# Attention and ternary FFN layer, one core: batch 0 made ahead of the weights, one staging area for three matrices, bf16 maxima, new orders

**Profile.** One profiled execution on the slowest core, in us unless ns is written; L12 is line 12 of the kernel. 1 busy time (PEld: TensorE's weight loads), 2 busy tenths in 40 slices (PEclk: granted clock), 3 DMA queues, 4 the chain that ended last, 5 costly groups with the idle time before them and its releaser, 6 DMA issues.

```text
span 1680.4 us, 26220 instructions
## 1 busy us (share of the span) xinstructions
PE 1503.2 (89%) x8571; PEld 665.5 (40%) x8666; DVE 1383.0 (82%) x2466; ACT 1077.9 (64%) x1765; POOL 838.6 (50%) x587
## 2 busy tenths in 40 slices
PE   0167799999999999999999999999999999999984
PEld 0021244444344444444444444444434444444433
DVE  3256898988989988988988988898888998888851
ACT  7116367666677667666677666766667766666662
POOL 2211254566554545556565455556655444545454
PEclk9757899999999999999999999999999999999997
DMA  6443132332332333332322222333322233333000
GB/s 250 122 57 54 31 57 64 64 63 39 57 61 51 57 56 64 64 64 55 44 61 53 55 56 60 64 64 63 44 57 56 52 55 54 64 51 52 13 7 13
DMA packets 79717, 99.49 MB, mean 59 GB/s; under 512 B 9440, under 2 KB 59872, under 8 KB 78560
## 3 DMA queue, kind: packets, MB, share of 16 engines
q1 hardware_dynamic: 79584, 97.82, 29.8%
HBM read 38.80 MB, written 8.39 MB: 28 GB/s over the span
## 4 chain that ended last, share of the span: by engine, by line
PE 71%; DVE 13%; ACT 6%; issue 4%; SPq 2%; DMA 2%; POOL 1%; DVEq 0%; POOLq 0%; ACTq 0%
PE pv L434 13%; PE s L419 13%; PE s L393 12%; PE ring L464 12%; PE ring L509 6%; PE ring L370 5%; ACT region L653 3%; PE ring L443 2%; SPq L291 2%; PE ring L475 2%; ACT y_last L698 2%; PE ring L381 2%; PE ring L496 2%; DVE h_res L929 1%; DVE maxima L899 1%
## 5 line engine op out<-in xcount | busy, mean ns | idle before, releaser
L899 DVE TENSOR_REDUCE maxima<-s 128x1 f32<-128x512 f32 x1024 | 661.1, 684 | 129.6 <-PE s L393 124.6
L653 ACT ACTIVATE region<-s 128x512 f32<-128x512 f32 x1024 | 567.0, 598 | 137.2 <-PE s L419 131.3
L1116 POOL TENSOR_TENSOR region<-region 128x512 f32<-128x512 f32 x192 | 259.9, 1354 | 422.7 <-DVE region L973 412.4
L393 PE MATMUL s<-region 96*128 96x512 bf16 x1024 | 374.4, 390 | 49.0 <-DMA region<-parts 41.2
L419 PE MATMUL s<-region 97*128 97x512 bf16 x1024 | 351.7, 384 | 10.2 <-ACT region L653 9.5
L434 PE MATMUL pv<-region,v_ext 128*32 128x512 f32 x2048 | 276.0, 612 | 0.0
L1117 POOL TENSOR_TENSOR region<-region 128x512 f32<-128x512 f32 x192 | 244.7, 1274 | 0.0
L393 PEld LDWEIGHTS s<-region 96*128 96x128 bf16 x1024 | 94.6, 97 | 257.1 <-DVE maxima L899 103.6
L419 PEld LDWEIGHTS s<-region 97*128 97x128 bf16 x1024 | 97.8, 98 | 219.3 <-ACT region L653 119.6
L669 ACT ACTIVATE region<-ring 128x512 f32<-128x512 f32 x128 | 72.7, 593 | 124.0 <-PE ring L475 124.0
L1114 POOL TENSOR_TENSOR region<-region 128x1024 f32<-128x1024 f32 x64 | 149.3, 2355 | 2.5
(11 more groups left out here) (108 smaller groups left out, 1891.2 us busy)
## 6 DMA issues: line engine op xcount, KB each, us to landing
region<-parts SPq DMA_DIRECT2D x768, 64.0 KB
x_in<-in_x SPq DMA_DIRECT2D x32, 256.0 KB, 3.7
c_in<-in_ctx SPq DMA_DIRECT2D x32, 256.0 KB, 4.4
x_res<-in_x SPq DMA_DIRECT2D x32, 256.0 KB, 2.9
out<-o_sb SPq DMA_DIRECT2D x32, 256.0 KB, 3.1
region<-in_wg_t SPq DMA_DIRECT2D x2, 2048.0 KB, 9.7
region<-in_wu_t SPq DMA_DIRECT2D x2, 2048.0 KB, 12.7
region<-in_wd_t SPq DMA_DIRECT2D x1, 2048.0 KB, 11.4
```

The lines of the kernel that those rows point to most:

```text
L393: pe.matmul(s1[p][:, :], q_stack[k][0:STACK, h, 128 * c:128 * (c + 1)], k_stack[k][0:STACK, h, :], start=True, stop=True).then_inc(s1_full ...
L653: act.activation(probs[:, n % 8, :], s2[n % 2][:, :], ACT.Exp, scale=SCALE).then_inc(exp_done, 1)
L899: dve.reduce_max(maxima[:, c, h:h + 1], s1[p][:, :], AXX).then_inc(s1_max[p], 1)
L1116: pool.tensor_tensor(o[:, :, 0, :], a[:, :, 0, :], a[:, :, 1, :], ALU.add)
```

**Starting point.**

| | before |
|---|---|
| time, median of 3 runs | 1683.28 us (1680.85 to 1684.06) |
| profiled execution | 1682.25 us, span 1680.4 us |
| PE matmul busy | 1503.2 us (89%) |
| DVE busy | 1383.0 us (82%) |
| ACT busy | 1077.9 us (64%) |
| POOL busy | 838.6 us (50%) |
| chain that ended last, by engine | PE 71%, DVE 13%, ACT 6%, issue 4%, the rest 6% |

**Task.**

```python
q, k, v = Wq @ layernorm(x) + bq, Wk @ ctx + bk, Wv @ ctx + bv    # 8 heads of 16 channels
q, k = rope(q), rope(k)                                            # half of each head's channels
x = x + Wo @ (softmax(q.T @ k / 4) @ v) + bo                       # scores: 512 x 512 per head
h = layernorm(x)                                                   # over the 512
gate, up = bitlinear(h, w_gate), bitlinear(h, w_up)                # 512 -> 2048
x = x + bitlinear(fwht(silu(gate) * up), w_down)                   # 2048 -> 512
# bitlinear: activations to 8 bit by their row's maximum,
# weights to -1, 0, 1 by the mean of |w| over the whole matrix
```

**Patch.** Activations of batch 0, with the constants that its projections need, are loaded first. The gate matrix follows on ACT's queue, once batch 0's inputs are there, and all three matrices are staged in the same place: three quarters in region[1], the last quarter in `y_last`. A matrix is loaded half by half once the matrix before it has been made ternary there, by waits in SyncE's list. Gate and up are cut into 4 pieces each, down stays at 8, and all pieces stand as calls in the steps' lists, where they act for batch 0 only; the readers and writers of region[1] and `y_last` in the first batch's FFN wait for the pieces. The row of ones in the k stacks is set by DVE in place of POOL. Row maxima are stored as bf16 and transposed with a bf16 identity into a bf16 view of the bank. The lists of all five engines and the order of users of the three shared PSUM banks (RING) are new. The core of the diff (the lists are shown in part):

```diff
-RING = {"v": 0, "wo": 2, "y0": 3, "zT2": 3, "mT": 1, "y1": 3, "zT3": 3, "y2": 3, "y3": 3, "xqT": 2, "gate0": 2,
-        "up0": 2, "gate1": 2, "up1": 2, "gate2": 2, "up2": 2, "gate3": 2, "up3": 2, "rope": -1, "turn": -1, "pass":
-        -1, "yT0": 3, "yT1": 3, "down": 3, "zT0": 2, "zT1": 2}
+RING = {"zT0": 3, "zT1": 3, "v": 0, "y0": 3, "wo": 2, "y1": 3, "mT": 1, "zT2": 3, "zT3": 3, "y2": 3, "y3": 3,
+        "xqT": 2, "gate0": 2, "up0": 2, "gate1": 2, "up1": 2, "gate2": 2, "up2": 2, "gate3": 2, "up3": 2, "rope":
+        -1, "turn": -1, "pass": -1, "yT0": 3, "yT1": 3, "down": 3}
 NRING = 3
 BANK = {name: i % NRING for i, name in enumerate(RING)}
-PIECES = (2, 2, 8)
+PIECES = (4, 4, 8)
 UPTO = [sum(PIECES[:i]) for i in range(4)]
-FIRST, LAST = -3, B + 4
+FIRST, LAST = -3, B + 5
...
-        maxima = sb("maxima", [128, KC, NH], F32)
+        maxima = sb("maxima", [128, KC, NH], BF16)
...
-        staging, weights = (region[0], region[1], region[1]), (wg, wu, wd)
+        weights = (wg, wu, wd)
         def piece(i, j, w):
             n = 8192 // PIECES[i]
             return w[:, n * j:n * (j + 1)]
         def staged(i, j):
-            if i == 2 and j >= 6:
-                return y_last[:, 1024 * (j - 6):1024 * (j - 5)]
-            return piece(i, j, staging[i])
+            n = 8192 // PIECES[i]
+            if n * j >= 6144:
+                return y_last[:, n * j - 6144:n * (j + 1) - 6144]
+            return region[1][:, n * j:n * (j + 1)]
...
+        def load_half(engine, i, h):
+            src, n = ((wg_t, HC), (wu_t, HC), (wd_t, IC))[i]
+            v = src.rearrange("(c p) n -> p c n", p=128)
+            dst = region[1][:, :].rearrange("p (c n) -> p c n", c=n)
+            half = slice(0, n // 2)
+            if h == 1:
+                half, rest = slice(n // 2, 3 * n // 4), slice(3 * n // 4, n)
+                engine.dma_start(y_last[:, :].rearrange("p (c n) -> p c n", c=n // 4), v[:, rest, :]) \
+                      .then_inc(w_in[i][h], 16)
+            engine.dma_start(dst[:, half, :], v[:, half, :]).then_inc(w_in[i][h], 16)
...
+            def load_weights(b, i, h):
+                if b != 0:
+                    return
+                sp.wait_ge(ternary, UPTO[i - 1] + 2 * (h + 1))
+                sp.nop(nofuse=True)
+                load_half(sp, i, h)
...
+                stack_max(t - 1)
+                load_consts(t + 1)
+                load_residual(t - 1)
+                load_late_consts(t + 2)
+                store(t - 4)
+                load(t + 2)
+                load_weights(t, 2, 0)
+                load_weights(t, 2, 1)
+                stack_part(t + 1, 0)
+                load_weights(t + 1, 1, 0)
+                load_weights(t + 1, 1, 1)
                 stack_part(t + 1, 1)
                 stack_part(t + 1, 2)
-                stack_max(t)
-                load_residual(t)
-                store(t - 3)
-                load(t + 3)
-                stack_part(t + 2, 0)
...
-            pe.wait_ge(setup_pool, 1)
-            weight_sum(0)
-            pe.wait_ge(consts_in, 16 * N_CONST)
-            pe.matmul(s2[0][:, 0:1], wo_c[:, :], proj_b["v"][:, :], start=True, stop=True) \
-              .then_inc(mean_mm, 1)
+            def gate_sum(b):
+                if b == 0:
+                    pe.wait_ge(setup_pool, 1)
+                    weight_sum(0)
...
-                    last = pe.transpose(bank("mT")[0:NH, 128 * c:128 * (c + 1)], maxima[:, c, :], eye[:, :])
+                    last = pe.transpose(bank("mT")[:, :].bitcast(BF16)[0:NH, 128 * c:128 * (c + 1)], maxima[:, c, :],
+                                        eye_b[:, :])
...
+                scores(t - 2, 30)
+                z_transpose(t - 3, 0)
+                score_max(t - 1, 26)
+                scores(t - 2, 31)
+                score_max(t - 1, 27)
+                weigh(t - 2, 6)
+                score_max(t - 1, 28)
+                score_max(t - 1, 29)
+                weigh(t - 2, 7)
+                z_transpose(t - 3, 1)
                 score_max(t - 1, 30)
+                score_max(t - 1, 31)
                 project_v(t)
+                hadamard(t - 3, 0)
                 attn_out(t - 2)
-                score_max(t - 1, 31)
-                hadamard(t - 3, 0)
+                hadamard(t - 3, 1)
+                max_transpose(t - 1)
                 z_transpose(t - 3, 2)
-                max_transpose(t - 1)
-                hadamard(t - 3, 1)
                 z_transpose(t - 3, 3)
                 hadamard(t - 3, 2)
+                up_sum(t)
                 hadamard(t - 3, 3)
+                scores(t - 1, 0)
+                score_max(t, 0)
                 xq_transpose(t - 2)
-                score_max(t, 0)
-                scores(t - 1, 0)
+                score_max(t, 1)
                 scores(t - 1, 1)
-                score_max(t, 1)
+                scores(t - 1, 2)
+                score_max(t, 2)
                 gate_up(t - 2, "gate", 0)
...
+            def load_gate(b, h):
+                if b == 0:
+                    act.wait_ge(loaded[0], 32)
+                    act.nop(nofuse=True)
+                    load_half(act, 0, h)
...
+                first_part(t + 1)
+                yT_out(t - 3, 0)
+                abs_piece(t + 1, 0, 2)
                 exps(t - 1, 16)
-                pass_out(t + 1)
-                first_part(t + 1)
                 exps(t - 1, 17)
+                abs_piece(t, 2, 1)
+                abs_piece(t - 1, 2, 6)
                 exps(t - 1, 18)
                 exps(t - 1, 19)
-                down_weights(t, 5)
                 exps(t - 1, 20)
+                abs_piece(t + 1, 0, 3)
+                second_part(t + 1)
+                abs_piece(t, 2, 2)
+                round_piece(t + 1, 0, 0)
+                round_piece(t + 1, 0, 1)
+                round_piece(t + 1, 0, 2)
+                round_piece(t - 2, 2, 7)
                 exps(t - 1, 21)
-                yT_out(t - 3, 0)
+                yT_out(t - 3, 1)
+                round_piece(t + 1, 0, 3)
                 exps(t - 1, 22)
                 exps(t - 1, 23)
                 exps(t - 1, 24)
-                down_weights(t, 6)
+                load_gate(t + 2, 1)
+                abs_piece(t + 1, 1, 0)
...
-            def clip_piece(i, j):
+            def gate_scale(b):
+                if b == 0:
+                    scale(0, pv, 1, 1)
+            def late_consts(b):
+                if b == 0:
+                    dve.wait_ge(late_consts_in, 16 * LATE_CONSTS)
+                    dve.tensor_copy(eye_b[:, :], eye[:, :]).then_inc(eye_ready, 1)
+                    dve.wait_ge(mean_mm, 2)
+                    mean_step(dve.tensor_tensor(out_bias[:, :], s2[0][:, 0:1], proj_b["o"][:, :], ALU.add), 2)
+            def up_scale(b):
+                if b == 0:
+                    scale(1, pv, 3, 3)
+                    mean_step(dve.tensor_scalar(w_half[:, 0:1], w_mean[:, 0:1], 0.5, None, ALU.mult), 4)
+                    mean_step(dve.tensor_scalar(w_half[:, 1:2], w_half[:, 0:1], w_mean[:, 1:2], INTER ** -0.5,
+                                                ALU.mult, ALU.mult), 5)
+            def down_scale(b):
+                if b == 0:
+                    scale(2, bank("v"), 4, 6)
+            def clip_piece(b, i, j):
+                if b != 0:
+                    return
                 dve.wait_ge(w_rounded, UPTO[i] + j + 1)
                 w = staged(i, j)
-                setup.link(dve, dve.tensor_scalar(w, w, ROUND - 1, ROUND + 1, ALU.max, ALU.min))
+                dve.tensor_scalar(w, w, ROUND - 1, ROUND + 1, ALU.max, ALU.min).then_inc(clipped, 1)
+                dve.wait_ge(clipped, UPTO[i] + j + 1)
                 dve.tensor_scalar(piece(i, j, flat(weights[i])), w, ROUND, None, ALU.subtract).then_inc(ternary, 1)
...
+                up_scale(t + 1)
                 reduce_scores(t, 31)
+                clip_piece(t - 2, 2, 6)
                 residual(t - 1)
-                down_weights(t, 4)
+                clip_piece(t + 1, 1, 0)
                 quant_factors(t - 1)
+                clip_piece(t - 1, 2, 0)
                 quant_x(t - 1)
-                quantise(t - 2)
+                clip_piece(t - 2, 2, 7)
+                clip_piece(t - 1, 2, 1)
+                clip_piece(t + 1, 1, 1)
+                clip_piece(t + 1, 1, 2)
+                clip_piece(t - 1, 2, 2)
                 reduce_scores(t + 1, 0)
-                norm1_apply(t + 2)
-                reduce_scores(t + 1, 1)
-                down_weights(t, 5)
-                reduce_scores(t + 1, 2)
-                glu(t - 1, 0)
-                clip_y(t - 2, 0)
-                reduce_scores(t + 1, 3)
-                reduce_scores(t + 1, 4)
-                down_weights(t, 6)
-                glu(t - 1, 1)
-                clip_y(t - 2, 1)
-                reduce_scores(t + 1, 5)
-                reduce_scores(t + 1, 6)
-                glu(t - 1, 2)
-                norm1_stats(t + 3)
```

(105 more changed lines are left out.)

255 lines of the change are left out of this document (126 added, 129 removed).

**Estimate beforehand.** The prediction took PE to bound the periods, behind a start where PE has almost nothing to do. It summed 1683 - 35 (start) + 3 (down's pieces) - 7 (transposes) - 10 (xq) = 1634 us, with 1606 to 1662 us for 8 in 10.

**Effect.** Faster: a run takes 2.6% less time than it did.

The changed kernel takes 1638.51 us (median of 4 runs, 1636.50 to 1640.19) against 1682.61 us for the kernel before (4 runs on the same chip): ratio 0.9738, 95% interval 0.9721 to 0.9755. The profiled executions differ by 1680.4 - 1634.7 = 45.7 us.

A forecast was written before the change was run, and what follows sets the result against it.

The forecast's parts named there:

- 32 us net for the start: Kernel's start: first row maximum from 97 to 62 us removes 35 us, less 3 us lost as down's pieces share steps.
- 17 us for the periods: All periods: 7 us from transposing row maxima in bf16 and 10 us from a shorter PE wait for xq.
- one load of 12 us that can't hide: Start: up shares gate's place, so its load, 12.0 us for one matrix, can't hide behind gate's rounding.
- the 3 us forecast: Steps 0 to 2: down's pieces share them with the batches, its load behind up; 3 us lost.
- what starts the pipeline earlier comes off the end: Start, ahead of the periods: any time by which the pipeline starts earlier shortens the kernel in full.
- The transposes in bf16: Each period: four f32 transposes of the maxima become bf16, 0.22 us a batch, 7 us in all.
- The wait for xq: PE ahead of xq's transpose: two products put ahead save half of 0.6 us a period, 10 us in all.
- 389.9 busy us of 400: PE in the periods: busy 389.9 of 400 us at full granted clock, so PE bounds them.
- The other side: Every period: new lists make a new wait, costing 42 us over 32 periods, 1694 us; slower by over 0.2% had chance 0.05.
- a new wait of 1.3 us at the maximum's transfer: Each period, at the maximum's transpose, its transfer and the first scores: 1.3 us, 42 us over 32 periods.

**Why the prediction was right in its sum and wrong in its terms.**

**The main cause.** The change took 1682.6 us to 1638.5 us in two halves of about equal size: by the profiled executions 23.2 us before batch 2's gate product, and 22.3 us in the 28 periods behind it, 46.79 to 45.99 us each. In the start, the first row maximum comes 24.7 us earlier, as batch 0 no longer stands behind the weights, and its small transfers no longer behind down's load. In the periods the new lists take 0.8 us of PE's waiting out of each, 2.35 to 1.54 us by the distances between starts: with f32 maxima the period is 46.03 us, with the old start 45.97 us, so neither of these made it. The prediction said 1634 us, from 32 us net for the start and 17 us for the periods. That the sum is right to 5 us is luck: one term was too large by 9 us and the other too small by 5 us, and of the second one's parts the transposes gave nothing, while the wait ahead of xq fell by 0.3 us a period and another grew by more.

**The start, right in kind, too large, and only partly due to the weights.** The prediction put the first row maximum at 62 us, from the weight work and one load of 12 us that can't hide. It came at 71.5 us, 24.7 us earlier than the first maximum before, which starts at 96.2 us; the 97.3 us that the prediction took for it is the first one on the chain. Rows of the changed kernel from the start, by time:

```profile
7.09 0.43 ACTq L261 DMA_DIRECT2D region<-in_wg_t  x1
...
8.28 0.65 SPq L273 DMA_DIRECT2D b_pass<-in_b_pass  x1
...
27.78 1.89 ACT L670 ACTIVATE wg<-region 128x2048 bf16<-128x2048 f32 x1
...
45.70 1.23 DVE L917 TENSOR_SCALAR wg<-y_last 128x2048 bf16<-128x2048 f32 x1
```

Gate was ternary at 46.9 us, 15.5 us later than the 31.4 us of the kernel before. Its load starts at 7.1 us in place of 0.7, behind batch 0's inputs. The last constant that the projection needs lands 13.5 us after its issue, while gate's load is under way, so the projection waits to 21.8 us; and gate's second half stands behind the projection's work in ACT's list, to 27.8 us. The prediction counted 12.0 us for the load that up adds, of which the chain shows 8.0 us, and nothing for what batch 0 puts ahead of gate; that is the larger part of the miss. The Trainium skill, DMA: Bandwidth & Descriptors, section "Issuing engines are not separate DMA queues", says that ACT's and SyncE's transfers run on the same DMA engines, so a load on ACT's queue isn't out of the way; the 13.5 us agree, though no run took gate's load away. What was lost behind the first maximum, 1.5 us, was half of the 3 us forecast.

The step "what starts the pipeline earlier comes off the end" held, but the prediction gave it all to the weights. With the old start put back under the new lists the kernel took 1647.1 us: the weights' new place is worth some 9 us, and the lists bring about as much again in the start (11.6 us each where batch 2's xq is transposed). One part of that is that SyncE issues batch 0's stack transfers ahead of down's 4 MB: this move alone in the kernel before brought the first score product from 95.6 to 85.5 us, but the time only from 1682.8 to 1677.6 us. Which moves bring the rest isn't shown.

**The transposes in bf16, wrong.** The prediction took 7 us from their busy time, 12.6 against 8.0 us. With f32 maxima back in the changed kernel it took 1637.7 us, the same. Four transposes are 0.13 us shorter in bf16, and the f32 product ahead of them is 0.10 us longer. A group's busy time doesn't hold what the switch costs its neighbour.

**The wait for xq: the order there matters, for another reason, and it is not where the waiting went.** The prediction expected half of the 0.6 us a period that PE waits for xq (the quantised input of gate and up, made by DVE) ahead of its transpose, because two small products of 0.22 us now stand there. Undoing this alone in the changed kernel cost 20.5 us (1659.1 us). But the same move alone in the kernel before gained nothing (1685.3 us), as the wait only passed to the copy of xqT (13.4 us per 1000). Two round trips follow attn_out (attention's output projection), DVE's to xq and ACT's to xqT, and work must cover both. With the last two of the six small products taken out again the changed kernel took 1661.2 us, 22.7 us longer.

The waits read from the starts show what the prediction missed. From attn_out to the first gate product PE waits 1.51 us a period before and 1.41 us after: ahead of xq's transpose it falls from 0.78 to 0.47 us and ahead of the maxima's transpose from 0.28 us to nothing, but ahead of and among the last two Hadamard groups it grows from 0.24 to 0.74 us, most of it a new wait for ACT's copy of z, their input. What is left is 0.07 us at attn_out, before alone, 0.06 us at the first score behind them, after alone, and 0.15 us ahead of gate in both. What the stretch gained is length: it takes 7.77 us in place of 8.56, so a Hadamard group of 0.89 us could leave it without longer waits. That group now covers the wait for attn ahead of attn_out, 0.24 us a period. Another 0.47 us a period was a wait for exponentials in the middle of the period, and it is gone. The prediction had neither of the two. They are read from the traces; no run made either of these moves alone, so how the 22 us divide among the moves stays open.

**Why PE looked full.** The prediction took 389.9 busy us of 400 as the measure of how tightly PE bounds a period, and put the period at 47.1 us from one early distance; over 28 periods it is 46.79 us. By the starts PE waits 2.35 us in each period of 46.87 us before and 1.54 us in 46.03 after, twice what the idle time says for the kernel before, as waits of less than some 0.16 us vanish behind the modelled durations.

**What the moves need around them.** Neither part pays on the old lists. With xq's move, score 31 ahead of attn_out and score 29 ahead of the last product with v, the kernel before took 1682.1 us. With xq's move and two more small products ahead of gate it took 1688.8 us. Each time the waits between attn_out and gate fell by 0.4 us a period, and those elsewhere rose by 0.3 and 0.6 us: for attn, and for exponentials held up behind a rounding on ACT. The first of these two left the Hadamard group behind attn_out, where the wait for attn grew from 0.24 to 0.48 us; in the changed kernel that group stands in just this place. The two parts together on the old lists, or either with the Hadamard group moved, were not run.

**The other side.** The forecast of a new wait of 1.3 us at the maximum's transfer didn't come: that wait is 0.5 us in total from 480 to 1480 us. The new wait that did come, for ACT's copy of z, is offset by those that shrank.

**What to carry to other kernels.**

In a loop bound by one engine's list, find the stretch in which it waits for a chain through the others and count the independent work that stands between the chain's ends; moving the consumer alone only shifts the wait to the next link. Then look at the whole period, by distances between starts: here the stretch that looked guilty kept its waits as it grew shorter, and the waits that went lay elsewhere. A good order is a joint property: undoing one move cost 20 us here, and making the same move alone gained none, so neither number is what the move is worth. At the start, compare each list with the order in which data is needed: a 4 MB load issued amid the first batch's small transfers cost 10 us at the first score and 5 us of the time.

**What the runs showed of the hardware.**

- A switch between f32 and bf16 on PE isn't free: eight Hadamard records took 0.99 us to the next start with bf16 behind them and 0.89 us with f32 behind them. The first product with v likewise starts 0.53 us after two bf16 scores where another bf16 product starts after 0.44 us.
- Matmul records overstate busy time: a small product is recorded with 0.38 us and the next starts after 0.22 us when nothing waits, so of 2.35 us of waiting in a period of the kernel before the idle time shows 1.2 us (10.1 us of 400).
- The transfer of the negated maxima (8 rows of 512 bf16) took 1.95 us when issued 9 us after a batch's 24 stack transfers and 7.46 us right behind them.
- Two independent products of 0.22 us were worth 22.7 us over the kernel by their place.
